# Local attention: value tiles of 128 tokens through a staging buffer, value blocks filled by transfers that read each row twice

## The edit

A buffer `vst` is laid over the first 2080 columns of the bias table of stage three, which is used later. `values` makes one tile of 128 tokens for the even heads (w even) or the odd heads (w odd), with one matmul where there were two; ScalarE copies it to `vst`. For each group of 32 tokens and each parity of heads one transfer writes its rows to the two windows that need them (to one at the ends of the two halves, with a transfer of its own for window 4). That is 18 transfers an item for 14, of 30 blocks for 14. The waits follow: ScalarE waits for the transfers of the item before, not for the weighing; the queue waits for the weighing. The bias table is loaded in two parts, the one under `vst` after the last item.

```diff
--- before.py
+++ after.py
@@ -172,6 +172,8 @@
         ao = sb("ao", [P, 2, 512])
         biasf = bias[:, :, :].rearrange("p h t -> p (h t)")
         shf, pxf, pTf, aof = (t[:, :, :].rearrange("p a n -> p (a n)") for t in (sh, px, pT, ao))
+        vst = biasf[:, 0:4 * PAIRS * VB].rearrange("p (r o q n) -> p r o q n", r=2, o=2, n=VB)
+        late_heads = 1 + 4 * PAIRS * VB // S
         homes = ((biasf[:, 0:1024], biasf[:, 1024:2048], biasf[:, 2048:3072]),
                  (biasf[:, 3072:4096], qTf[:, 0:1024], qTf[:, 1024:2048]),
                  (shf, aoTf[:, 0:1024], aoTf[:, 1024:2048]),
@@ -252,7 +254,7 @@
 
 
         p_full, v_full, t_full = sem("p_full"), sem("v_full"), sem("t_full")
-        v_even = [sem("v_even0"), sem("v_even1")]
+        v_even, v_edge, v_ones = [sem("v_even0"), sem("v_even1")], sem("v_edge"), sem("v_ones")
         v_done, t_done = sem("v_done"), sem("t_done")
         sq_done, n2_raw, n2_done, rn_done = sem("sq_done"), sem("n2_raw"), sem("n2_done"), sem("rn_done")
         parts_done, sum_done, rot_done = sem("parts_done"), sem("sum_done"), sem("rot_done")
@@ -352,20 +354,33 @@
                 sp.dma_start(xs[0:64, odd, WIN:KW], Z[0:64, b, :]).then_inc(xs_ready, 16)
                 sp.dma_start(xs[64:P, odd, WIN + 1:KW], Z[64:P, b, 0:S - 1]).then_inc(xs_ready, 16)
 
-            def spread_values(t, j, slot):
-
-                w = 2 * j + 2 * slot
-                for o in range(2):
-                    rows = slice(64 * o + WIN * slot, 64 * o + WIN * slot + WIN)
-                    sp.dma_start(vp[rows, w].rearrange("p q n -> p (q n)"),
-                                 vp[rows, 2 * j + 1].rearrange("p q n -> p (q n)")).then_inc(v_even[w // 4], 16)
+            def spread_values(v, o, first, blocks, done):
+
+                rows = slice(64 * o + WIN * (v % 2), 64 * o + WIN * (v % 2) + WIN)
+                src = vst[WIN * (v % 4):WIN * (v % 4) + WIN, v // 4, o].rearrange("p q n -> p (q n)")
+                sp.dma_start(vp[rows, first:first + blocks].rearrange("p w q n -> p w (q n)"),
+                             src.unsqueeze(1).broadcast_to([WIN, blocks, PAIRS * VB])).then_inc(done, 16)
+
+            def spread_first(t, o):
+
+                for v in range(3):
+                    spread_values(v, o, v, 2, v_even[0])
+                spread_values(3, o, 3, 1, v_even[0])
+
+            def spread_second(o):
+
+                for v in range(4, 7):
+                    spread_values(v, o, v, 2, v_even[1])
+                spread_values(7, o, 7, 1, v_even[1])
 
             def layer(l, first, last):
                 for n in range(B):
                     t = l * B + n
                     sp.wait_ge(v_done, 4 * t + 1)
-                    spread_values(t, 0, 0)
-                    spread_values(t, 0, 1)
+                    if t == 0:
+                        sp.wait_ge(v_ones, 1)
+                    wait(sp, o_full, 4 * t - 2)
+                    spread_first(t, 0)
                     if n == B - 1 and not last:
                         for kind in range(2):
                             sp.wait_ge(p_full, 8 * t + 5 + kind)
@@ -373,9 +388,7 @@
                     if n < B - 1 or not last:
                         load_xs(t + 1, (n + 1) % B, (n + 1) % 2)
                     sp.wait_ge(v_done, 4 * t + 2)
-                    spread_values(t, 1, 0)
-                    wait(sp, o_full, 4 * t)
-                    spread_values(t, 1, 1)
+                    spread_first(t, 1)
                     if n == B - 1 and not last:
                         for kind in range(2):
                             sp.wait_ge(p_full, 8 * t + 7 + kind)
@@ -386,8 +399,10 @@
                         sp.wait_ge(ct_full, t - 1)
                         load_w2(l)
                     sp.wait_ge(v_done, 4 * t + 3)
-                    spread_values(t, 2, 0)
-                    spread_values(t, 2, 1)
+                    wait(sp, o_full, 4 * t)
+                    for o in range(2):
+                        spread_values(3, o, 4, 1, v_edge)
+                    spread_second(0)
                     if n == B - 1 and not last:
                         sp.wait_ge(v_full, 4 * t + 4)
                         load_v(l + 1)
@@ -395,11 +410,12 @@
                         sp.wait_ge(po_full, t)
                         load_o(l)
                     sp.wait_ge(v_done, 4 * t + 4)
-                    spread_values(t, 3, 0)
+                    spread_second(1)
 
             load_xs(0, 0, 0)
             layer(0, True, False)
-            sp.dma_start(bias[:, :, :], bass.AP(relu_dram.ap().tensor, 0, [[1, P], [384, H], [1, S]])).then_inc(rel_in, 16)
+            sp.dma_start(bias[:, late_heads:H, :], bass.AP(relu_dram.ap().tensor, 384 * late_heads,
+                                                           [[1, P], [384, H - late_heads], [1, S]])).then_inc(rel_in, 16)
             for l in range(1, DEPTH - 1):
                 layer(l, False, False)
             layer(DEPTH - 1, False, True)
@@ -409,6 +425,11 @@
                 sp.dma_start(s3w[:, k * P:k * P + P], a[name]).then_inc(ld_s3, 16)
             sp.wait_ge(v_full, 4 * ITEMS)
             sp.dma_start(s3wo, a["L1_attn_Wo"]).then_inc(ld_wo3, 16)
+            for n in range(2):
+                sp.wait_ge(v_even[n], 128 * ITEMS)
+            sp.wait_ge(v_edge, 32 * ITEMS)
+            sp.dma_start(bias[:, 0:late_heads, :], bass.AP(relu_dram.ap().tensor, 0,
+                                                           [[1, P], [384, late_heads], [1, S]])).then_inc(rel_in, 16)
             sp.wait_ge(o_full, 4 * ITEMS)
             sp.wait_ge(parts_done, 8 * ITEMS)
             sp.dma_start(mw1, a["L1_ffn_w1"].rearrange("e m f -> m e f")).then_inc(ld_s4, 16)
@@ -599,11 +620,10 @@
                     pe.wait_ge(ld_v, (i // B) * 16 + 16)
 
                 wait(pe, v_done, 4 * i + w)
-                for o in range(2):
-                    mm = nc.tensor.matmul(vbank[64 * o:64 * o + 64, :], xs[:, odd, (2 * w + 1) * WIN:(2 * w + 3) * WIN],
-                                          wv[:, :].rearrange("p (a o d) -> p o a d", o=2, d=DH)[:, o],
-                                          start=True, stop=True)
-                mm.then_inc(v_full, 1)
+                r, o = w // 2, w % 2
+                nc.tensor.matmul(vbank[:, :], xs[:, odd, WIN + r * P:WIN + r * P + P],
+                                 wv[:, :].rearrange("p (a o d) -> p o a d", o=2, d=DH)[:, o],
+                                 start=True, stop=True).then_inc(v_full, 1)
 
             def scores(i, k):
 
@@ -634,7 +654,9 @@
                 r, g = k // 2, k % 2
                 pe.wait_ge(pt_done, 4 * i + k + 1)
                 if g == 0:
-                    pe.wait_ge(v_even[r], (96, 128)[r] * i + (96, 128)[r])
+                    pe.wait_ge(v_even[r], 128 * i + 128)
+                    if r == 1:
+                        pe.wait_ge(v_edge, 32 * i + 32)
                 wait(pe, ao_done, 4 * i + k)
                 wait(pe, ot_done, 4 * i + k)
                 for q in range(4):
@@ -1005,10 +1027,10 @@
             def take_values(i, j):
 
                 act.wait_ge(v_full, 4 * i + j + 1)
-                if j < 3:
-
-                    wait(act, o_full, 4 * i - 2 + j)
-                nc.scalar.copy(vp[:, 2 * j + 1, :, 0:DH], vbank[:, :].rearrange("p (a d) -> p a d", d=DH)).then_inc(v_done, 1)
+                wait(act, v_even[j // 2], 128 * i)
+                if j < 2:
+                    wait(act, v_edge, 32 * i)
+                nc.scalar.copy(vst[:, j // 2, j % 2, :, 0:DH], vbank[:, :].rearrange("p (a d) -> p a d", d=DH)).then_inc(v_done, 1)
 
             def take_turned(i, c, s):
                 r, half, kind = c // 4, (c // 2) % 2, c % 2
@@ -1456,6 +1478,7 @@
                     if not p0 and 3 <= 8 * (t - ITEMS) + s < 12:
                         prepare(0, 0, 8 * (t - ITEMS) + s - 3, LN_S3)
 
+            nc.vector.memset(vst[:, :, :, :, DH:VB], 1.0).then_inc(v_ones, 1)
             step(0, 0, True, False, False, False)
             step(1, 1, True, True, False, False)
             step(2, 0, True, True, True, False)
@@ -1557,7 +1580,7 @@
             step(ITEMS, 0, False, True, True)
             step(ITEMS + 1, 1, False, False, True)
             step(ITEMS + 2, 0, False, False, False)
-            dve.wait_ge(rel_in, 16)
+            dve.wait_ge(rel_in, 32)
             shift3(0, 0)
             step3(0, 0, True, False)
             for b in range(1, B - 2, 2):
```

## The program it belongs to

```python
def local_attention(q, k, v):
    b, h, n, d = q.shape          # 8, 16, 256, 64
    w = WINDOW                    # 32
    nw = n // w                   # 8
    bq, bk, bv = (t.reshape(b, h, nw, w, d) for t in (q, k, v))
    def look(t):
        p = jnp.pad(t, ((0, 0), (0, 0), (1, 0), (0, 0), (0, 0)))
        return jnp.concatenate([p[:, :, :nw], p[:, :, 1:]], axis=3)
    bk2, bv2 = (look(bk), look(bv))
    ...
    sim = jnp.einsum('bhwie,bhwje->bhwij', bq, bk2) * QK_SCALE
    sim = jnp.where(mask, -jnp.finfo(sim.dtype).max, sim)
    attn = jax.nn.softmax(sim, -1)
    out = jnp.einsum('bhwij,bhwje->bhwie', attn, bv2)
    return out.reshape(b, h, n, d)
```

## Where the time went without the edit

| what | value |
|---|---|
| time, median of 3 runs (lowest to highest) | 2293.52 us (2290.82 to 2293.6) |
| time of the profiled execution | 2291.98 us |
| its span | 2290.2 us |
| TensorE busy (share of the span) | 2184.3 us (95%) |
| VectorE / ScalarE / GpSimd busy | 1623.2 / 1359.8 / 1545.9 us |
| packets of the hardware queue, share of 16 engines | 78.69 MB, 13.6% |
| from 1003.28 to 1037.70 us (one item): TensorE / VectorE / ScalarE / GpSimd busy | 34.31 / 28.27 / 22.02 / 30.23 us of 34.42, granted clock 1.00 |

### Its profile

The page is one execution under the profiler, slowest core; times in us unless marked ns, Lnnn a source line. Parts: engine busy times, 40 slices in busy tenths (PEclk is TensorE's granted clock), DMA queues, the critical chain, the costliest instruction groups (busy, mean ns, idle before and its releaser), DMA issues.

```text
span 2290.2 us, 81696 instructions
## 1 busy us (share of the span) xinstructions
PE 2184.3 (95%) x34912; PEld 1491.4 (65%) x34912; DVE 1623.2 (71%) x2859; ACT 1359.8 (59%) x2770; POOL 1545.9 (67%) x914
## 2 busy tenths in 40 slices
PE   7889999999999999999999999999999788879997
PEld 5446666666666666666666666666666455557775
DVE  3668788788788788788788788788786356523332
ACT  2246666666666666666666666666665488844342
POOL 1299889889889889889888888888886111101111
PEclk9899999999999999999999999999999799989999
DMA  4011113211121111211122111221112100000000
GB/s 121 3 37 34 32 36 97 50 36 33 31 70 45 31 38 42 58 47 33 31 56 51 40 37 33 58 56 33 31 37 60 40 2 2 2 1 6 1 6 10
DMA packets 77273, 83.92 MB, mean 37 GB/s; under 512 B 24932, under 2 KB 48754, under 8 KB 76914
## 3 DMA queue, kind: packets, MB, share of 16 engines
q1 hardware_dynamic: 76914, 78.69, 13.6%
HBM read 26.55 MB, written 1.07 MB: 12 GB/s over the span
## 4 chain that ended last, share of the span: by engine, by line
PE 66%; DVE 15%; issue 10%; ACT 6%; POOL 3%; SPq 0%; ACTq 0%; DMA 0%; POOLq 0%; DVEq 0%
PE bank L582 9%; PE bank L663 7%; PE bank L675 6%; PE quad L916 5%; DVE n L1365 5%; PE lnbank L603 4%; PE quad L652 4%; PE bank L593 4%; ACT qk L1003 4%; PE quad L644 3%; PE quad L619 3%; PE quad L905 3%; PE bank L683 3%; PE quad L629 3%; ACT px L1133 2%
## 5 line engine op out<-in xcount | busy, mean ns | idle before, releaser
L1358 DVE TENSOR_TENSOR qk<-bank,tab 128x1024 f32<-128x1024 f32 x384 | 468.6, 1220 | 194.9 <-ACT qk L1003 194.8
L1696 POOL TENSOR_TENSOR rn<-n2m,cst 128x16 f32<-128x16 f32 x192 | 562.6, 2930 | 16.0
L1692 POOL TENSOR_TENSOR qk<-qk 128x1024 f32<-128x1024 f32 x192 | 454.7, 2368 | 157.1 <-DVE qk L1358 157.1
L1003 ACT ACTIVATE qk<-bank 128x512 f32<-128x512 f32 x384 | 226.9, 591 | 315.1 <-PE bank L582 315.1
L582 PE MATMUL bank<-wqk,xs 128*128 128x512 f32 x768 | 405.2, 610 | 1.6 <-DVE qk L1358 0.9
L1700 POOL TENSOR_TENSOR qk<-qk,rn 128x1024 f32<-128x1024 f32 x192 | 365.3, 1903 | 28.1 <-POOL rn L1696 0.9
L593 PEld LDWEIGHTS bank<-cst,qk 128*128 128x128 f32 x1536 | 191.8, 141 | 215.0 <-issue 170.8
L593 PE MATMUL bank<-cst,qk 128*128 128x128 f32 x1536 | 231.8, 274 | 10.7 <-POOL qk L1700 10.7
L1365 DVE TENSOR_REDUCE n<-qk 128x16 f32<-128x1024 f32 x192 | 232.1, 1209 | 0.0
L603 PE MATMUL lnbank<-wv,xs 128*64 128x512 f32 x768 | 208.0, 620 | 0.0
L582 PEld LDWEIGHTS bank<-wqk,xs 128*128 128x128 f32 x768 | 134.8, 191 | 63.2 <-ACT kT L1024 38.1
(11 more groups left out here) (350 smaller groups left out, 3883.2 us busy)
## 6 DMA issues: line engine op xcount, KB each, us to landing
vp<-vp SPq DMA_DIRECT2D x672, 65.0 KB, 2.0
wqk<-in_L_ffn_Wqkv SPq DMA_DIRECT2D x24, 256.0 KB, 3.5
wv<-in_L_ffn_Wqkv SPq DMA_DIRECT2D x6, 512.0 KB, 4.0
wo<-in_L_ffn_Wo SPq DMA_DIRECT2D x6, 512.0 KB, 4.3
xs<-Z SPq DMA_DIRECT2D x48, 64.0 KB, 2.4
xs<-Z SPq DMA_DIRECT2D x48, 63.8 KB, 2.1
bias<-rel_by_distance SPq DMA_DIRECT2D x1, 2048.0 KB, 9.6
vp<-in_L_ffn_w SPq DMA_DIRECT2D x1, 2048.0 KB, 8.5
```

The source lines that it names most:

```text
L1003: nc.scalar.activation(qk[:, square_of(s), :], bank[s % 2][:, :], ACT.Square).then_inc(sq_done, 1)
L1358: tt(qk[:, both, :].rearrange("p o (h d) -> p o h d", d=DH), heads(bank[c % 2][:, :]).unsqueeze(1).broadcast_to([P, 2, PAIRS, DH]), table. ...
L1692: tt(direct, direct, swapped, ALU.add).then_inc(sum_done, 1)
L1696: tt(rn[:, m % 2, :], n2m[:, :], const("mhalf"), ALU.pow).then_inc(rn_done, 1)
```

## Forecast, written ahead of the run

The prediction took TensorE, busy 34.31 of 34.42 us an item, as the bound, with VectorE and GpSimd also near full. Two calls x 48 items x 0.10 us = 9.6 us off 2293.5 gave 2284 us, range 2271 to 2296.

## Timing with the edit

The kernel needs nearly the same time, 0.18% less.

| | before | after |
|---|---|---|
| time, median of 22 runs each | 2293.69 us | 2289.03 us |
| ratio, 95% interval | | 0.9982 (0.9976 to 0.9988) |
| span of the profiled execution | 2290.2 us | 2287.2 us |

The change makes the kernel 4.7 us faster, 0.18%. The prediction was 2284 us, 9.6 us faster: the right way, a little under half the size.

A forecast was written before the change was run, and what follows sets the result against it.

The forecast's parts named there:

- A full tile spares about 0.10 us a call: TensorE's value calls: one full tile for a pair saves up to 0.15 us, part of it weight load that stays; gain 0.10.
- The calls of slots 1 and 3 do not count, being beside a chain of ScalarE and VectorE: Two of an item's four value calls: TensorE ends up waiting for the divided output, so a shorter call lengthens that wait.
- Two calls do count, those of slots 5 and 7: The two other value calls of an item: on the chain of waits, so each gains 0.10 us.
- The sum, 2 calls x 48 items x 0.10 us = 9.6 us: Second stage, 48 items: 2293.5 - 9.6 = 2284 us; all four calls at 0.15 us would give 2265 us, thought too much.
- The transfers fit: Value transfers, 18 an item for 14: the tightest lands at 1040.3 us, its reader at 1043.78, leaving 3.4 us.
- The late half of the bias table costs nothing: Bias table of stage three: loading part of it late is off the chain; no size given.

## Afterwards

### Why the prediction had the way right and the size wrong

The prediction was 2284 us, from 9.6 us saved; 4.7 us came (2293.69 to 2289.03 us). An item of the second stage is eight slots, with a value call in slots 1, 3, 5 and 7. The main cause of the gain: in one of the four, that of slot 7, a full-width tile spares TensorE 0.15 us that nothing else takes back. With the full tile in that call alone the kernel took 2287.36 us against 2292.93, 5.6 us faster and no less than with all four. The main cause of its small size: in slots 1 to 6 TensorE ends up waiting for VectorE, so that nothing saved there shortens the item. With full tiles in all four calls an item takes 34.27 us, with one in slot 7 alone 34.26 or 34.27, and with one in slot 5 alone 34.41 or 34.42, as with none.

- *A full tile spares about 0.10 us a call.* Too small. The prediction took part of the pair's 0.15 us for a weight load that stays. In slots 1, 5 and 7 TensorE is through with the call and the line behind it 0.14 to 0.16 us sooner; in slot 5 some 0.04 of it is in the call and 0.11 behind it, where the next weights now load 0.43 us ahead of their matmul. That the two come to the 0.15 us between the pair and a projection of the same width is in part luck, as on the same chain of waits the full tile itself takes 1.05 us and not the projection's 0.86. In slot 3 the line behind waits for a copy by ScalarE, and the two lines take 2.05 us in place of 1.97; with VectorE relieved of half of its sums of squares they take 1.82 in place of 1.97.
- *The calls of slots 1 and 3 do not count, being beside a chain of ScalarE and VectorE.* Right. That chain took 12.09 us before and after, and TensorE now waits 0.18 us for its end in each item.
- *Two calls do count, those of slots 5 and 7.* This is the step that failed. Slot 5's does not: with the full tile there alone the kernel took 2295.73 us against 2292.93, and an item 34.41 us as before. The chain of waits ran through TensorE there, but a neighbour was a hair behind. The place is the second hidden matmul of slot 6 (the first layer of the feed-forward part). VectorE's timeline in the kernel before (the sum of squares, L1365, then the product that this matmul waits for, L1415):

```profile
1011.79 1.21 DVE L1365 TENSOR_REDUCE n<-qk 128x16 f32<-128x1024 f32 x1
1012.91 0.47 DVE L1415 SCALAR_TENSOR_TENSOR hT<-bank,b1a,ge 128x256 f32<-128x256 f32 x1
```

  and the matmul itself (L675) behind the transposes of queries and keys (L593), in TensorE's timeline of the same kernel:

```profile
1012.93 0.60 PE L593 MATMUL bank<-cst,qk 128*128 128x128 f32 x4
1013.44 1.13 PE L675 MATMUL bank<-lnt,w 128*128 128x256 f32 x4
```

  VectorE ends at 1013.38 and the matmul starts at 1013.44. The transposes before it take 0.44 us on the chain of waits, so TensorE's own work would have had it start at about 1013.37, within 0.1 us of that. VectorE is busy without a gap of note from 1003.73 to 1013.38, so TensorE coming 0.16 us sooner moves nothing. After the change VectorE's rows (L1387 and L1437), then the weight load of the same matmul (L697), read:

```profile
1012.45 1.21 DVE L1387 TENSOR_REDUCE n<-qk 128x16 f32<-128x1024 f32 x1
1013.58 0.47 DVE L1437 SCALAR_TENSOR_TENSOR hT<-bank,b1a,ge 128x256 f32<-128x256 f32 x1
```

```profile
1014.11 0.73 PEld L697 LDWEIGHTS bank<-lnt,w 128*128 128x128 f32 x4 [0.24 <-DVE hT L1437]
```

  TensorE waits for it in the open. In the 29 items between 500 and 1500 us it waited for this product 13 times, 2.1 us in all, before the change, and 29 times, 7.2 us in all, after it; with the full tile in slot 5 alone 29 times too, 7.1 us in all. That VectorE is in the way shows in a run too: with its sums of squares halved, 1.9 us less work for it in an item, the kernel before went from 2292.75 to 2284.07 us.
- *The sum, 2 calls x 48 items x 0.10 us = 9.6 us.* It had one call too many and each call too small, and the two errors partly cancel: two calls at the measured 0.15 us would have made 14.4 us. One call of 0.15 us in 48 items is 7.2 us, about 7 by the items' 34.41 and 34.27 us. Of it 5.7 are left in the second stage of the two profiled executions (1675.3 to 1669.6 us from its first seeding matmul to the first projection of the third stage): one item had a pause of 0.85 us, and the last two gave back 0.5 us, where TensorE waited 0.54 us for a transfer. The first stage of these two executions was 3.4 us longer after the change and the part behind the second 0.7 us shorter, which makes the 3.0 us between their spans. How the 4.7 us between the medians divide is not shown, as there is one trace of each kernel.
- *The transfers fit.* Right in effect. With the new transfers and the old matmuls the ratio was 1.0003 (0.9993 to 1.0012). The margin was 2.2 us, not 3.4, as one issue of the four took 2.1 us. In the last item it was not enough: TensorE waited 0.54 us with the change, and 0.76 us with the new transfers and the old matmuls.
- *The late half of the bias table costs nothing.* From the first projection of the third stage to the end it took 512.3 us before and 511.6 after; in the six other kernels, with the late load or without it, 512.1 to 514.6, so a cost under some 2 us would not show.

TensorE was busy for 34.31 of 34.42 us, and yet in slots 1 to 6 a saving on it was worth nothing. The Trainium skill ("Perfetto Trace Analysis", Identifying the Most-Contended Engine) warns that the busy share of matmuls is not a good measure of how close TensorE is to its roofline. The trace agrees that the share is a poor guide, as 0.15 us could be taken from the calls of slots 1 and 5 without a shorter item.

### What to carry to other kernels

In a pipeline where several engines are near full, a saving counts only in the stretch where its engine ends the last wait. The chain of waits names one of two near-tied engines; before counting on a saving of 0.15 us, look for the next instruction that takes data from another engine and see how long before its start that data was ready.

Replace a pair of half-width float32 tiles by one full tile where the data allows it: the gain is small, 0.15 us a pair at 512 columns, and about two thirds of it shows in the line behind. Where that line waits for another engine, as in slot 3 here, there is no gain.

After one limit is lifted, ask for the next. Here an item took 34.42 us with VectorE ending the waits in slots 1 to 6, 34.16 with VectorE relieved, where TensorE had no idle time left, and 34.00 with full tiles as well, where TensorE waited for GpSimd: three engines within 0.42 us.

### What the runs showed of the hardware

The first stage, with the same instructions in each of these kernels, varied by over 3 us between profiled executions: the matmul that seeds the second stage started at 102.6 us before, at 106.0 after, at 103.3 with the full tile in slot 7 alone and at 105.3 with that in slot 5 alone. There is one such execution of each kernel, so whether a shift belongs to the kernel or to the execution is open. Windows of the first stage, kernel before and kernel after:

```profile
40.00:70.00 30.00, 26.92 (x131) 20.50 (x130) 22.96 (x29) 10.96 (x18) 2.01 (x2) 1.00 0.00 1
70.00:100.00 30.00, 24.59 (x103) 15.06 (x101) 18.69 (x31) 8.00 (x14) 6.88 (x7) 0.78 0.02 5
```

```profile
40.00:70.00 30.00, 28.03 (x129) 21.02 (x128) 20.57 (x27) 11.54 (x19) 2.01 (x2) 0.94 0.00 1
70.00:100.00 30.00, 25.46 (x105) 15.69 (x102) 21.52 (x33) 7.49 (x13) 6.04 (x6) 0.83 0.02 5
```

The granted clock fell from its level of 2.4 GHz to that of 1.2 GHz for part of the stage (in windows of 2 us of the kernel before it reads 0.51 at 78 to 80 us, 1.00 from 80 to 90 and 0.50 from 92 on), and where the first stage was the longer a part of that lay before 70 us (0.94 over 40 to 70 us in place of 1.00). The same values of 0.94 and 0.83 stand in the executions with full tiles alone, with the transfers alone and with slot 5 alone, three kernels without an edit common to all. What decides when the clock falls was not tested. The third and fourth stage together varied by 3 us as well (511.6 to 514.6). For a change worth 0.2% this is as large as the effect, so the time of an item in the steady part is the better measure.

In one item of the kernel after, from 373.37 to 408.48 us, TensorE paused once in the weighing, and the item took 35.11 us in place of 34.27. With VectorE relieved as well such an item took 37.22 us, with 0.95 of the clock, and with full tiles in all four calls but the old transfers 35.81 us. In all three the pause (0.90, 1.85 and 1.60 us) stands behind the 46th of the same 64 matmuls, and it ended with nothing that the profile shows. The kernel before and the one with the new transfers alone had no such pause, so the transfers do not make it. The two kernels with a full tile in one call had theirs at another place, the same in both, in the last item (0.70 and 0.79 us). This points to the place in the program and not to the work; its cause is open.

A weight load of 64 columns took 136 ns and one of 128 columns 190 ns (medians, float32). The Trainium skill ("TensorE: Matmul & The Clock Gate", LDWEIGHTS (loading the stationary operand)) puts it at about columns / 1.2 in ns, an estimate of 53 and 107 ns. The measured difference of 54 ns agrees with the 53 between them, and the traces have some 83 ns on top of each.
